# Factor r of the second attention layer: DMA through memory in place of a product and a copy

### What is the reference?

```python
h = jnp.maximum(_layernorm(x), 0.0)
x = x + _L0_gnn_ref(h, adj, Wq, Wk, Wv, Wo)      # softmax attention, 8 heads
h = jnp.maximum(_layernorm(x), 0.0)
x = x + _L1_gnn_ref(h, adj, W, b, attn)          # one head
h = jnp.maximum(_layernorm(x), 0.0)
x = x + _L2_gnn_ref(h, adj, W, a)                # the change is here
h = jnp.maximum(_layernorm(x), 0.0)
x = x + _L3_gnn_ref(h, W, a, adj)

def _L2_gnn_ref(x, adj, W, a):
    h = (x @ W).reshape(b, n, H, D)              # H = 8, D = 32
    s_i = einsum('bnhd,hd->bnh', h, a[:, :D])
    s_j = einsum('bnhd,hd->bnh', h, a[:, D:])
    e = leaky_relu(s_i[:, :, None] + s_j[:, None], 0.2)
    alpha = softmax(where(adj != 0, e, -inf), axis=2)
    return elu(einsum('bijh,bjhd->bihd', alpha, h))
```

### What was edited?

The row of each head goes from the partition that holds it to a scratch tensor in memory (one DMA of 8 rows by 512), and from there to all 128 partitions by one broadcast read per head, issued by SyncE. The product on TensorE, the copy on ScalarE and the split of r into two parts on VectorE are gone; r is passed as plain float32. The order of all engines is worked out anew, in other stages too.

```diff
 ORDER = {
     "PE": """
-        ... B.v2.0 B.factors.0 A.turn.5 ... A.pv0.0 B.spread.0 A.score0.10 A.turn.7 B.spread.1 ... A.pv0.2 B.pv2.0 B.pv2.1
+        ... A.turn.3 B.v2.0 A.score0.7 A.turn.4 A.score0.8 B.factors.0 ... A.turn.14 B.pv2.0 A.score0.18 A.turn.15 A.score0.19 B.pv2.1
...
     "DVE": """
-        ... A.score0.12 B.weights2.0 B.weights2.1 ... B.weights2.15 A.score0.24 A.halve0.0 A.score0.25 ... A.score0.29 B.weights2.16
+        ... A.score0.13 B.weights2.0 A.score0.14 B.weights2.1 ... B.weights2.15 A.score0.24 A.score0.25 A.score0.26 A.score0.27 B.weights2.16
...
     "POOL": """
-        B.stats.0 A.qk.2 A.qk.3 B.elu2.0 A.stats.1 B.stats.1 A.edges_next.0 A.edges_next.1 A.stats_next.0
+        B.stats.0 A.qk.2 A.qk.3 B.elu2.0 A.stats.1 A.edges_next.0 A.stats_next.0 A.edges_next.1 B.stats.1
...
     "SP": """
-        A.qk.2 A.qk.3 A.load_next.0 A.qk_next.0 A.qk_next.1
+        A.qk.2 A.qk.3 B.spread.0 B.spread.1 B.spread.2 B.spread.3 B.spread.4 B.spread.5 B.spread.6 B.spread.7
+        A.load_next.0 A.qk_next.0 A.qk_next.1
...
+        r_dram = nc.dram_tensor("r_rows", (H, N), F32).ap()
-        r_split = sb("r_split", [P, N], F32R)
+        r_min = sb("r_min", [DK, N])
...
+            def spread(b, s, h):                                   # SyncE
+                c, g = h // G, h % G
+                if h == 0:
+                    sp.wait_ge(r_ok.sem, r_ok.at(b, 1))
+                    if later(b, 1):
+                        sp.wait_ge(w2_ok.sem, w2_ok.at(b - 1, C * NT))
+                        for ok in r_all_ok:
+                            sp.wait_ge(ok.sem, ok.at(b - 1, 16 * C))
+                    sp.dma_start(r_dram[:, :], r_min[0:H, :]).then_inc(r_out.sem, 16)
+                    sp.wait_ge(r_out.sem, r_out.at(b, 16))
+                if h == G:
+                    sp.wait_ge(w2_ok.sem, w2_ok.at(b, NT))
+                sp.dma_start(r_all[:, g, :], r_dram[h:h + 1, :].broadcast_to([P, N])).then_inc(r_all_ok[g].sem, 16)
...
-            def spread(b, s, h):                                   # TensorE
-
-                if h == 0:
-                    pe.wait_ge(r_ok.sem, r_ok.at(b, 1))
-                    pe.wait_ge(B.v_ok.sem, B.v_ok.at(b, 2))
-                if h >= 2:
-                    pe.wait_ge(r_all_ok.sem, r_all_ok.at(b, h - 1))
-                pe.matmul(B.pair[:, (h % 2) * N:(h % 2 + 1) * N], pick[:, h, :], r_split[:, :],
-                          start=True, stop=True).then_inc(r_psum.sem, 1)
...
             def out2(b, s, c):
...
-                    pe.wait_ge(r_all_ok.sem, r_all_ok.at(b, H))
+                    pe.wait_ge(B.v_ok.sem, B.v_ok.at(b, 2))
...
-            def spread(b, s, h):                                   # ScalarE
-                act.wait_ge(r_psum.sem, r_psum.at(b, h + 1))
-                if h == G:
-                    act.wait_ge(w2_ok.sem, w2_ok.at(b, NT))
-                act.activation(r_all[:, h % G, :], B.pair[:, (h % 2) * N:(h % 2 + 1) * N], ACT.Copy).then_inc(r_all_ok.sem, 1)
...
             def factors(b, s, k):                                  # VectorE
                 dve.wait_ge(rgf_ok.sem, rgf_ok.at(b, 1))
-                dve.tensor_scalar(r_split[0:DK, :], rgf[0:DK, :], 1.0, None, ALU.min).then_inc(r_hi.sem, 1)
-                dve.wait_ge(r_hi.sem, r_hi.at(b, 1))
-                dve.scalar_tensor_tensor(out=r_split[DK:2 * DK, :], in0=rgf[0:DK, :], scalar=1.0,
-                                         in1=r_split[0:DK, :].bitcast(F32), op0=ALU.min,
-                                         op1=ALU.subtract).then_inc(r_ok.sem, 1)
+                if later(b, 1):
+                    dve.wait_ge(r_out.sem, r_out.at(b - 1, 16))
+                dve.tensor_scalar(r_min[:, :], rgf[0:DK, :], 1.0, None, ALU.min).then_inc(r_ok.sem, 1)
...
             def weights2(b, s, k):
...
                 if j == 0:
-                    dve.wait_ge(r_all_ok.sem, r_all_ok.at(b, h + 1))
+                    dve.wait_ge(r_all_ok[g].sem, r_all_ok[g].at(b, 16 * (c + 1)))
```

More of the change, by code:

```diff
@@ L34 @@
 STACK_REST = 16 * (4 - SP_QUARTERS) * G
-CONSTS = 11
+CONSTS = 9
 QK_AFTER = 2
@@ L84 @@
     "PE": """
[L85 to L94, removed]
@@ L95 @@
-        B.pv2.13 B.pv2.14 B.pv2.15 A.turn_norm.1 B.out2.1 A.h1.0 A.proj1.0 A.proj1.1 A.score1.0 A.score1.1
-        A.score1.2 B.turn_norm.1 A.turn.32 A.score1.3 B.v3.0 A.turn.33 A.turn_norm_next.0 B.sums3.0 A.turn.34
+        A.v.0 A.score0.0 A.score0.1 A.qk.2 A.qk.3 A.score0.2 A.score0.3 B.turn_norm.0 A.turn.0 A.score0.4 A.turn.1
+        A.score0.5 B.sums2.0 A.turn.2 A.score0.6 A.turn.3 B.v2.0 A.score0.7 A.turn.4 A.score0.8 B.factors.0 A.turn.5
+        A.pv0.0 A.score0.9 A.turn.6 A.score0.10 A.turn.7 A.score0.11 A.turn.8 A.score0.12 A.turn.9 A.score0.13
@@ new lines @@
+        A.pv0.1 A.turn.10 A.score0.14 A.turn.11 A.score0.15 A.turn.12 A.score0.16 A.pv0.2 A.turn.13 A.score0.17
+        A.turn.14 B.pv2.0 A.score0.18 A.turn.15 A.score0.19 B.pv2.1 A.turn.16 A.score0.20 A.turn.17 A.score0.21
+        A.turn.18 A.out0.0 A.pv0.3 A.score0.22 A.turn.19 A.score0.23 B.pv2.2 B.pv2.3 B.pv2.4 B.pv2.5 A.pv0.4
+        A.turn.20 A.score0.24 A.turn.21 A.score0.25 B.pv2.6 A.turn.22 A.score0.26 A.turn.23 B.pv2.7 A.score0.27
+        A.turn.24 A.score0.28 A.pv0.5 A.turn.25 A.score0.29 A.turn.26 B.out2.0 A.score0.30 A.turn.27 A.score0.31
@@ L97 @@
+        B.pv2.8 B.pv2.9 A.pv0.6 A.turn.28 A.turn.29 A.turn.30 A.turn.31 A.out0.1 A.pv0.7 B.pv2.10 B.pv2.11 A.wo.0
+        B.pv2.12 B.pv2.13 B.pv2.14 B.pv2.15 A.turn_norm.1 B.out2.1 A.h1.0 A.proj1.0 A.proj1.1 A.score1.0 A.score1.1
+        A.score1.2 B.turn_norm.1 A.turn.32 A.score1.3 B.v3.0 A.turn_norm_next.0 A.turn.33 B.sums3.0 A.turn.34
         A.qk_next.0 A.qk_next.1 A.turn.35 B.masks_next.0 B.masks_next.1 A.pv1.0 B.masks_next.2 B.masks_next.3
@@ L100 @@
     "DVE": """
[L101 to L105, removed]
@@ L106 @@
-        A.score0.22 A.score0.23 B.weights2.14 B.weights2.15 A.score0.24 A.halve0.0 A.score0.25 A.score0.26
-        A.score0.27 A.score0.28 A.score0.29 B.weights2.16 B.weights2.17 B.weights2.18 B.weights2.19 B.weights2.20
-        A.score0.30 A.score0.31 B.weights2.21 B.weights2.22 A.den0.1 B.weights2.23 B.weights2.24 B.weights2.25
+        B.stats.0 A.score0.0 A.score0.1 A.qk.2 B.norm.0 A.qk.3 A.score0.2 A.score0.3 B.turn_norm.0 A.score0.4
+        A.score0.5 B.sums2.0 A.score0.6 A.score0.7 A.score0.8 B.factors.0 A.score0.9 A.score0.10 A.score0.11
@@ new lines @@
+        A.score0.12 A.score0.13 B.weights2.0 A.score0.14 B.weights2.1 B.weights2.2 A.score0.15 A.score0.16
+        B.weights2.3 A.score0.17 B.weights2.4 B.weights2.5 A.score0.18 A.score0.19 B.weights2.6 A.den0.0 A.score0.20
+        B.weights2.7 B.weights2.8 A.score0.21 B.weights2.9 B.weights2.10 B.weights2.11 A.score0.22 A.halve0.0
+        A.score0.23 B.weights2.12 B.weights2.13 B.weights2.14 B.weights2.15 A.score0.24 A.score0.25 A.score0.26
+        A.score0.27 B.weights2.16 A.score0.28 B.weights2.17 A.score0.29 B.weights2.18 B.weights2.19 A.score0.30
@@ L109 @@
+        B.weights2.20 A.score0.31 B.weights2.21 B.weights2.22 B.weights2.23 B.weights2.24 A.den0.1 B.weights2.25
         B.weights2.26 B.weights2.27 A.halve0.1 B.weights2.28 B.weights2.29 B.weights2.30 B.weights2.31 A.wo.0
-        A.stats.1 B.out2.0 A.norm.1 A.turn_norm.1 B.out2.1 B.elu2.0 A.h1.0 B.stats.1 A.proj1.0 A.proj1.1 B.norm.1
-        A.score1.0 A.stats_next.0 A.score1.1 A.score1.2 B.turn_norm.1 A.norm_next.0 A.score1.3 B.edge_sums3.0
+        A.stats.1 A.norm.1 B.out2.0 A.turn_norm.1 A.stats_next.0 B.out2.1 A.h1.0 B.elu2.0 A.proj1.0 A.proj1.1
@@ L112 @@
+        B.stats.1 A.score1.0 B.norm.1 A.score1.1 A.score1.2 B.turn_norm.1 A.norm_next.0 A.score1.3 B.edge_sums3.0
         A.turn_norm_next.0 B.edge_sums3.1 B.edge_sums3.2 B.edge_sums3.3 B.edges3.0 A.qk_next.0 A.qk_next.1
-        B.edges3.1 B.edges3.2 B.edges3.3 B.masks_next.0 B.values3.0 B.values3.1 B.values3.2 B.values3.3
-        B.masks_next.1 A.pv1.0 A.elu1.0 B.masks_next.2 B.masks_next.3 B.store.0
+        B.edges3.1 B.edges3.2 B.edges3.3 B.values3.0 B.values3.1 B.masks_next.0 B.masks_next.1 B.values3.2
@@ L115 @@
+        B.values3.3 A.pv1.0 B.masks_next.2 B.masks_next.3 A.elu1.0 B.store.0
     """,
     "ACT": """
[L117 to L125, removed]
@@ L126 @@
-        B.edge_sums3.1 B.edge_sums3.2 A.qk_next.0 B.edge_sums3.3 A.qk_next.1 A.turn.35 B.edges3.0 B.edges3.1
-        B.edges3.2 B.edges3.3 A.elu1.0 B.store.0
+        A.v.0 A.qk.2 A.qk.3 A.exp.0 A.exp.1 B.turn_norm.0 A.turn.0 A.exp.2 A.exp.3 A.turn.1 A.turn.2 A.exp.4
+        A.turn.3 A.exp.5 A.exp.6 B.factors.0 A.turn.4 A.turn.5 A.exp.7 A.exp.8 A.turn.6 A.exp.9 A.turn.7 A.turn.8
+        A.exp.10 A.exp.11 A.turn.9 A.exp.12 A.turn.10 A.turn.11 A.exp.13 A.exp.14 A.turn.12 A.exp.15 A.exp.16
+        A.turn.13 A.turn.14 A.exp.17 A.turn.15 A.exp.18 A.turn.16 A.turn.17 A.exp.19 A.turn.18 A.exp.20 A.out0.0
@@ new lines @@
+        A.turn.19 A.exp.21 A.halve0.0 A.exp.22 A.turn.20 A.exp.23 A.turn.21 A.exp.24 A.turn.22 A.turn.23 A.exp.25
```

(27 more changed lines are left out.)

### What does the profiler show before the change?

One profiled execution on the slowest core, in us unless ns is written; L12 is line 12 of the kernel. 1 busy time (PEld: TensorE's weight loads), 2 busy tenths in 40 slices (PEclk: granted clock), 3 DMA queues, 4 the chain that ended last, 5 costly groups with the idle time before them and its releaser, 6 DMA issues.

```text
span 2002.9 us, 40126 instructions
## 1 busy us (share of the span) xinstructions
PE 1755.4 (88%) x15328; PEld 1307.8 (65%) x15328; DVE 1560.4 (78%) x3721; ACT 1167.9 (58%) x2531; POOL 314.6 (16%) x415
## 2 busy tenths in 40 slices
PE   2678999898989989898998989899898999999863
PEld 2456676766767676676757667675766767676733
DVE  5346878788887878888787888878888887888763
ACT  0545658485655748465674946567494756658312
POOL 1101030211202011111202121120202112030010
PEclk7889999999999999999999999999999999999976
DMA  2303030221303022131302112130212203021000
GB/s 86 85 32 85 22 90 18 74 54 33 96 25 93 17 69 54 40 88 33 89 29 54 54 53 76 33 95 23 65 42 59 69 33 95 23 79 29 1 11 11
DMA packets 67582, 106.05 MB, mean 53 GB/s; under 512 B 17856, under 2 KB 28224, under 8 KB 67392
## 3 DMA queue, kind: packets, MB, share of 16 engines
q1 hardware_dynamic: 56896, 78.30, 14.5%
q0 software_dynamic: 10496, 25.18, 4.3%
HBM read 27.92 MB, written 8.39 MB: 18 GB/s over the span
## 4 chain that ended last, share of the span: by engine, by line
PE 49%; DVE 28%; ACT 15%; issue 5%; POOL 1%; SPq 1%; DMA 0%; DVEq 0%; ACTq 0%
PE A_ring L585 8%; PE A_ring L455 7%; PE B_bank L720 6%; PE A_ring L650 6%; PE B_pair L650 6%; DVE B_probsT L1110 6%; DVE probs L982 5%; ACT probs L787 4%; PE A_sums L603 4%; PE A_ring L565 3%; ACT A_probsT L794 3%; PE B_pair L455 3%; PE B_bank L455 2%; ACT B_probsT L849 2%; DVE qk_lo L972 2%
## 5 line engine op out<-in xcount | busy, mean ns | idle before, releaser
L787 ACT ACTIVATE probs<-probs,neg_max 128x512 f32<-128x512 f32 x576 | 417.0, 729 | 120.5 <-DVE neg_max L982 118.4
L982 DVE CUSTOM_DVE_ANT_0 probs<-A_ring,mask 128x512 f32<-128x512 f32 x576 | 387.1, 686 | 103.2 <-PE A_ring L565 86.3
L585 PE MATMUL A_ring<-ident,probs 128*128 128x128 f32 x2304 | 348.2, 276 | 30.0 <-DVE qk_lo L972 13.9
L794 ACT ACTIVATE A_probsT<-A_ring 128x512 f32<-128x512 f32 x576 | 338.4, 601 | 58.5 <-PE A_ring L585 56.4
L585 PEld LDWEIGHTS A_ring<-ident,probs 128*128 128x128 f32 x2304 | 260.5, 140 | 160.8 <-ACT probs L787 94.1
L1110 DVE SCALAR_TENSOR_TENSOR B_probsT<-r_all,gf,adjT 128x512 f32<-128x512 f32 x512 | 352.3, 741 | 6.4 <-ACT r_all L834 4.6
L565 PE MATMUL A_ring<-k_stack,q_stack 128*128 128x512 f32 x512 | 237.0, 469 | 29.2 <-ACT A_val L782 11.7
L424 POOL TENSOR_SCALAR adjT<-adjT 128x2048 bf16<-128x2048 bf16 x16 | 30.4, 1899 | 841.3 <-DVE B_probsT L1110 841.3
L565 PEld LDWEIGHTS A_ring<-k_stack,q_stack 128*128 128x128 f32 x512 | 95.5, 189 | 75.7 <-issue 33.1
L720 PE MATMUL B_bank<-B_probsT,B_val 128*32 128x512 f32 x1024 | 136.2, 604 | 4.5 <-DVE B_probsT L1110 3.2
L720 PE MATMUL B_bank<-B_probsT,gf 128*32 128x512 f32 x1024 | 134.9, 599 | 0.0
(11 more groups left out here) (200 smaller groups left out, 3628.7 us busy)
## 6 DMA issues: line engine op xcount, KB each, us to landing
adj_in<-in_adj SPq DMA_DIRECT2D x32, 512.0 KB, 4.7
q_stack<-qk_hi SPq DMA_DIRECT2D x256, 64.0 KB, 2.5
k_stack<-qk_hi SPq DMA_DIRECT2D x256, 64.0 KB, 2.0
x_in<-in_x SPq DMA_DIRECT2D x16, 512.0 KB, 4.0
q_stack<-qk_lo POOLq DMA_DIRECT2D x128, 64.0 KB, 2.3
k_stack<-qk_lo POOLq DMA_DIRECT2D x128, 64.0 KB, 2.4
q_stack<-qk_lo SPq DMA_DIRECT2D x128, 64.0 KB, 2.0
k_stack<-qk_lo SPq DMA_DIRECT2D x128, 64.0 KB, 2.0
```

Of the source, the lines that this page charges most:

```text
L585: mm = pe.transpose(bank[:, m * P:(m + 1) * P], probs[:, k % RING, m * P:(m + 1) * P], ident[:, :])
L787: act.activation(probs[:, k % RING, :], probs[:, k % RING, :], ACT.Exp, scale=-1.0, bias=neg_max[:, k:k + 1], accum_out=den[:, k:k + 1]).t ...
L794: act.activation(A.probsT[:, slot, :], bank, ACT.Copy).then_inc(kept.sem, 1)
L982: dve.tensor_tensor_reduce(out=probs[:, k % RING, :], in0=bank, in1=mask[s][:, t, :], scale=1.0, scalar=3e38, op0=ALU.add, op1=ALU.min, ac ...
```

### What were the times without the change?

| | |
|---|---|
| median of 3 runs | 2006.99 us (2006.55 to 2007.7) |
| the profiled execution's own time | 2004.65 us |
| its span | 2002.9 us |
| PE busy | 1755.4 us (88%) |
| DVE busy | 1560.4 us (78%) |
| ACT busy | 1167.9 us (58%) |
| POOL busy | 314.6 us (16%) |
| mean granted TensorE clock | 0.972 of full speed |
| chain that ended last | PE 49%, DVE 28%, ACT 15%, issue 5% |

### Did it help?

The edit cost 2.2% of the run time.

The kernel became slower: 2047.82 us (median of 4 runs, 2047.4 to 2053.13) against 2006.77 us before, a ratio of 1.0216 (95% interval 1.02 to 1.0232).

A forecast was written before the change was run, and what follows sets the result against it. It took the full engines in the first layer's scores, TensorE fullest, as the bound: 2.8 us a batch over 16 batches gives 45 us, TensorE alone 29; taking 39 off 2006.77 us it predicted 1968 us, range 1938 to 1996.

The forecast's parts named there:

- the first r arrives 5 to 6 us after VectorE's minimum, about when the weights begin now: First layer's scores: write 2 us plus read 3.2 us bring r after the minimum at 998.6 us; weights began at 1004.5.
- landing times: DMA of r: estimated 2 us for the small write and 3.2 us for a 256 KB broadcast read.
- nearly idle: DMA engines in the first-layer score stretches: claimed to have room, share 0.01 to 0.20.
- my sentence on the other side: VectorE's waits for r and refill plus POOL's late step: 5.5 us a batch against 2.8 saved, about 2050 us; slower 0.12.
- two waits of 2 us: VectorE before r's write and read in series, and again before the refill: some 2 us each time.
- GpSimd's normalisation step: POOL's reordered step, in the slower case: comes late behind the adjacency load by another 1.5 us a batch.
- the refill of heads 4 to 7: Second four reads, startable once 16 first-half weights are done: 3 us, just covered by four VectorE score blocks.
- 39 us: Whole kernel: the gain taken from the 45 us, part given back where TensorE or VectorE ends last anyway.
- 2.8 us per graph on the chain of waits: First-layer scores: products 0.70, copies 1.46 and subtraction 0.68 us saved per batch; 45 us over 16 batches.
- my second bound: TensorE alone, the fullest engine: eight products of 0.23 us in each of 16 batches, 29 us.
- the stretch is full and TensorE sets it: 32 blocks of first-layer scores: no engine has room, TensorE fullest at 9.65 us of 10, clock at full 2.4 GHz.
- moves in the later layers: Later layers: the new order also moves things there; counted as nothing.

### Why was the prediction wrong?

I forecast 1968 us (1938 to 1996) and faster with 0.83; it was 2047.82 us, 2.2% slower than before. Two steps failed, one of them decisive.

**The main cause.** Beside r, the row of 512 numbers per head that now travels by DMA, SyncE has 24 other transfers to issue at this place of each graph: those that stack q and k for the score products of the next four heads. They stand ahead of r in its order, so r goes out late, and VectorE waits for it 3.2 us per graph (mean) while TensorE runs dry. With 8 of the 24 given to GpSimd, so that stack transfers and r no longer meet, the same kernel took 2001 us.

**The step that turned the sign: "the first r arrives 5 to 6 us after VectorE's minimum, about when the weights begin now".** I costed the DMA way by its landing times (a write of 2 us, a read of 3.2) and took the issuing engine as idle. It was not. SyncE was in the middle of the 24 stack transfers, which take 0.6 us each to issue. The write left 4.5 us behind VectorE's minimum, the operation that makes r (median), and the first weight started at 9.2 us, where VectorE was ready at 6.1. The figures I did estimate were fair: from the write's issue to the first landing some 5 us. Most of the loss lies in this stage: from the minimum to the output projection 49.95 us per graph instead of 47.28, over 15 graphs 40 us, where the medians differ by 41.

The trace of the kernel before had shown it. There SyncE issued the same transfers until 1003.52 us in the graph that I read, 5.4 us behind its minimum at 998.16. I called the DMA engines nearly idle by a share of 0.20, but that was a mean over 10 us; from the minimum to 1003.5 us the share was 0.41.

The cause was shown from both sides. With r left out but for the first graph the kernel took 1993 us, so bringing r as it was done costs 55 us. With the same transfers issued by GpSimd it took 2016 us. With the write and first reads moved ahead of eight of SyncE's stack transfers, VectorE's wait for r was gone (54 to 5 us in all) but the kernel still took 2045 us: now the stacks came too late for the 17th of the graph's 32 score products, the first that reads them. With four of these eight given to GpSimd and four still behind the reads it took 2028 us: all were issued in time, but the DMA engines were full of r (share 0.86 to 0.95), the four landed in 3.9 us instead of 2.0, and TensorE waited for them. With all eight given to GpSimd it took 2001 us, with every transfer still made and 46.2 us per graph as with r free. So there is a stretch of about 9 us, between the minimum and the 17th score product, in which SyncE's queue and the DMA engines owe two users something, and whichever comes second makes an engine wait. What lies between 2001 and 1993 us is the last graph (86.5 us from its minimum to the end, 78.2 with r free), which has no first-layer work to run beside the wait for r.

The Trainium skill, on the page "DMA: Bandwidth & Descriptors", section "Issuing engines are not separate DMA queues", says that transfers of different engines run on the same 16 DMA engines and interleave; the trace agrees: with r issued by GpSimd beside SyncE's stack transfers, four reads landed in 5.2 us (median) instead of 3.7 without them. It adds that issuing from several engines saves only sequencer time, "which is usually small relative to the DMA itself". For one stack transfer that holds here, 0.6 us against 2.0 us to land; 24 in a row took 15.6 us, and that decided.

**The size of the wait** was in my sentence on the other side: 2050 us, from two waits of 2 us and 1.5 us for GpSimd's normalisation step, which the new order moves. That the total came near was luck, as its parts were not. The first wait was 3.2 us; the second, for the refill of heads 4 to 7, was seen in the last graph alone; and for GpSimd's step VectorE waited 9.2 us in all instead of 3.3, while the stretches behind the output projection took no longer in sum than before (1025.3 and 1025.4 us). The rest was made by the clock: behind the idle stretch the granted clock dropped (0.63 over 3 us in the graph shown, after 4 us with TensorE busy 1.20). It did so in eight of 15 graphs, which took 51.2 us for the stage in the mean, against 48.6 in the seven without; their waits were only 0.8 us longer.

**The size of the gain: 39 us, from 2.8 us per graph on the chain of waits.** It was 10.5 us when r cost nothing. The stage shortened by 1.1 us per graph, and so did TensorE's busy time in it, less than the 1.85 us (8 x 0.23) of my second bound. The copies (1.46 us on the chain) and the subtraction (0.68) ran on engines that were not the limit over the stage as a whole, though the chain had passed through them; that they gave nothing is my reading of these busy times, as no run took the three pieces away one by one. In the old order the same removal gave 0.5 us per graph (2001 us) for nearly the same fall of TensorE's busy time, so even TensorE's share comes back whole only if the order lets it. And with the new order and r free 1.5 us was given back in half of the graphs after the output projection, where the clock dips.

**What held:** the stretch is full and TensorE sets it; the refill for heads 4 to 7 is covered in all graphs but the last; in the kernel after, moves in the later layers count for nothing (68.6 and 68.5 us behind the output projection in the median graph). The new order was not a cause of the loss: with the old one the DMA way took 2094 us.

### What carries over to other kernels?

When a transfer takes the place of a product, cost it from the moment at which its issuing engine gets to it: list what that engine still has to issue then, times the issue time of one, before adding landing times. The trace of the kernel before shows that list already. Check the other user of that queue too: moving one ahead may only choose who waits. And what the chain of waits passes through is no sum of savings; where one engine is full over the stage, expect no more than its share.

### What did the runs show of the hardware?

- In the kernel after, SyncE's issues of 64 KB take 0.6 us each, also with nothing to wait for, while one lands in 2.0 us. Four broadcast reads of 256 KB are issued in 1.76 us by SyncE, and in 2.18 us by GpSimd when that engine issued them.
- Four such reads keep the DMA engines busy for some 4 us (share 0.84, 252 GB/s). With four transfers of 64 KB issued just behind them (share 0.86 to 0.95, 237 to 311 GB/s), these took 3.9 us to land (3.7 to 4.5) instead of 2.0.
- A small write and the first read back took 5.1 us from issue to use in series in the graph shown: 1.7 us until the read was issued, and 3.4 us for the read.
- After 4 us in which TensorE was busy 1.20 us, the granted clock was 0.63 over the next 3 us and 0.92 over the 7 us behind. An estimate of what the drop cost: graphs with it were 2.6 us longer in the mean than those without, of which 0.8 us is their longer wait, so some 1.8 us each.
